# Four neighbouring nodes on a partition in the two node stages of a two-layer graph network

### What is the reference?

```python
def L0(h, src, dst, etype, norm, weight, w_comp, loop_weight, h_bias):
    W_rel = einsum('rb,bdf->rdf', w_comp, weight)
    agg = segment_sum(h[src] * norm, etype * N + dst)        # per relation and node
    return relu(einsum('rnd,rdf->nf', agg, W_rel) + h_bias + h @ loop_weight)

def L1(x, i, j, edge_attr, We, be, W1, b1, W2, b2, eps, gamma, beta):
    agg = segment_sum(x[j] + (edge_attr @ We + be), i)
    out = relu(((1 + eps) * x + agg) @ W1 + b1) @ W2 + b2
    return layernorm(out) * gamma + beta

x = layernorm(x + L0(x, src, dst, ...))
x = layernorm(x + L1(x, src, dst, edge_attr, ...))
```

### Which lines change?

A group of 512 nodes is laid out so that partition p holds nodes 4 p to 4 p + 3: a partition's four rows are one 2 KB piece in DRAM, for the loads of x and x1 and for the stores of x1 and out. Where nodes run along columns (of PSUM, or of the activations that serve as stationary operand), tile j now is every fourth column, from column j, so that the one-hot windows keep nodes in their natural order. In stage 3 the four products with `self_diag` write strided columns and all come ahead of the four window products. The last group is one transfer on 84 partitions, and the counts waited for follow.

```diff
--- before.py
+++ after.py
@@ -56,8 +56,8 @@
     NG = -(-N // GP)
     NT = NG * T
     LAST = (NG - 1) * GP
-    LAST_T = (N - LAST) // P
-    LAST_R = N - LAST - LAST_T * P
+    LAST_P = (N - LAST) // T
+    assert LAST_P * T == N - LAST
     EG = -(-E // GP)
     ET = EG * T
     EROWS = (ET + 1) * P
@@ -410,7 +410,7 @@
 
         def rows_count(k, u, before=0):
 
-            return before + 16 * (k + 1) + 16 * last(k, u)
+            return before + 16 * (k + 1)
 
         def groups_of(u):
 
@@ -418,7 +418,7 @@
 
         def nodes2(u):
 
-            return 16 * groups_of(u) + 16 * (u == (NG - 1) % U)
+            return 16 * groups_of(u)
 
         def stored_before(k, u, before=0):
 
@@ -426,15 +426,17 @@
 
         def stored2(s):
 
-            return 16 * (NG // 2 + s)
+            return 16 * len(range(s, NG, 2))
 
         def rows_and_tiles(dram, tiles, k, u):
 
             if last(k, u):
-                mid = LAST + LAST_T * P
-                return [(tiles_of(dram[LAST:mid, :]), tiles[:, 0:LAST_T, :]),
-                        (dram[mid:N, :], tiles[0:LAST_R, LAST_T, :])]
-            return [(tiles_of(dram[bass.ds(node0(k, u), GP), :]), tiles)]
+                return [(fours_of(dram[LAST:N, :]), tiles[0:LAST_P, :, :])]
+            return [(fours_of(dram[bass.ds(node0(k, u), GP), :]), tiles)]
+
+        def nodes_of(cols, j):
+
+            return cols.rearrange("f (p j) -> f p j", j=T)[:, :, j]
 
         def tiles_of(rows):
             return rows.rearrange("(j p) d -> p j d", p=P)
@@ -1344,7 +1346,7 @@
                     pe.wait_ge(nodes_loaded[u], rows_count(k, u))
                     need(pe, lhs2, i - 1)
                     for j in range(T):
-                        ins = pe.transpose(bank[0 + u % 2][:, j * P:(j + 1) * P], xin[:, u, j, :], ident[:, :])
+                        ins = pe.transpose(nodes_of(bank[0 + u % 2][:, :], j), xin[:, u, j, :], ident[:, :])
                     ins.then_inc(turned2, 1)
                 pk, pu, p, ok = node_group(k, u, 1)
                 if ok:
@@ -1366,7 +1368,7 @@
                     need(pe, y2, p - 1)
                     pe.wait_ge(act2, p + 1)
                     for j in range(T):
-                        ins = pe.transpose(bank[4 + s][:, j * P:(j + 1) * P], act_t[:, s, j * P:(j + 1) * P],
+                        ins = pe.transpose(bank[4 + s][:, j * P:(j + 1) * P], nodes_of(act_t[:, s, :], j),
                                            ident[:, :])
                     ins.then_inc(back2, 1)
 
@@ -1399,7 +1401,7 @@
                     pe.matmul(bank[6 + s][:, :], ones_row[0:96, :], b2_rows[0:96, :, :], start=True, stop=False,
                               skip_group_check=True)
                     for j in range(T):
-                        ins = pe.matmul(bank[6 + s][:, j * D:(j + 1) * D], act_t[:, s, j * P:(j + 1) * P],
+                        ins = pe.matmul(bank[6 + s][:, j * D:(j + 1) * D], nodes_of(act_t[:, s, :], j),
                                         w2_sb[:, :], start=False, stop=(j == T - 1), skip_group_check=True)
                     ins.then_inc(o3, 1)
                 pk, pu, p, ok = node_group(k, u, 13)
@@ -1418,10 +1420,11 @@
                     pe.wait_ge(nodes_loaded[pu], rows_count(pk, pu, nodes2(pu)))
                     pe.wait_ge(hot3, p + 1)
                     for j in range(T):
-                        pe.matmul(b[:, j * P:(j + 1) * P], xin[:, pu, j, :], self_diag[:, :],
-                                  start=True, stop=False, skip_group_check=True)
+                        pe.matmul(nodes_of(b[:, :], j), xin[:, pu, j, :], self_diag[:, :],
+                                  start=(j == 0), stop=False, skip_group_check=True)
+                    for j in range(T):
                         ins = pe.matmul(b[:, j * P:(j + 1) * P], mwin[:, pu, j, 0:D], hot[:, pu % 3, j, :],
-                                        start=False, stop=True, skip_group_check=True)
+                                        start=False, stop=(j == T - 1), skip_group_check=True)
                     ins.then_inc(sum3, 1)
                 pk, pu, p, ok = node_group(k, u, 2)
                 if ok:
```

### What did one profiled run look like?

The page is one execution under the profiler, slowest core; times in us unless marked ns, Lnnn a source line. Parts: engine busy times, 40 slices in busy tenths (PEclk is TensorE's granted clock), DMA queues, the critical chain, the costliest instruction groups (busy, mean ns, idle before and its releaser), DMA issues.

```text
span 1421.4 us, 35160 instructions
## 1 busy us (share of the span) xinstructions
PE 1240.9 (87%) x6715; PEld 835.0 (59%) x6715; DVE 1290.6 (91%) x5278; ACT 779.3 (55%) x2306; POOL 960.2 (68%) x1253
## 2 busy tenths in 40 slices
PE   0649999999999999698898989589999999999995
PEld 0514444444444444466666667368888888888874
DVE  3739999999999999699999999449999999999998
ACT  0014333433344333366666667338777777787876
POOL 3637777777777774567776777567677777776732
PEclk9879999999999999799999999679999999999997
DMA  2272332323333332599999999388988888899872
GB/s 54 39 107 71 81 75 69 82 71 73 76 69 80 75 68 61 150 269 260 261 260 258 269 262 242 94 198 231 231 230 226 227 232 223 223 233 230 227 207 64
DMA packets 430864, 229.70 MB, mean 162 GB/s; under 512 B 57470, under 2 KB 419935, under 8 KB 430816
## 3 DMA queue, kind: packets, MB, share of 16 engines
q1 hardware_dynamic: 257248, 123.06, 35.9%
q10 hardware_dynamic: 154752, 76.82, 18.6%
q0 software_dynamic: 18816, 29.33, 9.3%
HBM read 147.63 MB, written 81.46 MB: 161 GB/s over the span
## 4 chain that ended last, share of the span: by engine, by line


## 5 line engine op out<-in xcount | busy, mean ns | idle before, releaser
L1249 PE MATMUL bank<-basis_sb,xg_t 128*128 128x512 f32 x784 | 382.7, 610 | 27.3 <-DVE msgs L939 25.7
L1451 ACT ACTIVATE seeds<-bank,coef 128x128 f32<-128x128 f32 x588 | 166.9, 366 | 306.8 <-PE bank L1249 273.8
L1476 ACT ACTIVATE marks<-marks,shift,rstd 128x128 f32<-128x128 f32 x588 | 256.6, 487 | 28.5 <-DVE shift L1193 23.9
L761 POOL DMA_INDIRECT edge_rows<-edge_now,place_now x196 | 202.9, 1035 | 92.1 <-issue 46.7
L675 POOL DMA_INDIRECT xg<-in_x,src_now x196 | 203.5, 1039 | 79.5 <-POOL src_now L670 39.8
L781 POOL DMA_INDIRECT xg<-x_rows,xg x196 | 210.5, 1074 | 62.2 <-issue 47.7
L1249 PEld LDWEIGHTS bank<-basis_sb,xg_t 128*128 128x128 f32 x784 | 138.2, 191 | 165.8 <-issue 82.8
L939 DVE SCALAR_TENSOR_TENSOR msgs<-bank,coef,msgs 128x128 f32<-128x128 f32 x784 | 210.7, 335 | 0.7 <-PE bank L1249 0.7
L791 POOL TENSOR_TENSOR seeds<-marks,beta_sb 128x512 f32<-128x512 f32 x98 | 124.7, 1272 | 114.6 <-DVE shift L1193 107.8
L1074 DVE SCALAR_TENSOR_TENSOR marks<-count_up,group_start,marks 128x512 f32<-128x512 f32 x196 | 144.2, 736 | 15.0 <-DMA marks<-msg_rows 10.9
L1421 PEld LDWEIGHTS bank<-self_diag,marks 128*128 128x128 f32 x784 | 127.4, 193 | 46.4 <-issue 46.4
(11 more groups left out here) (171 smaller groups left out, 2447.6 us busy)
## 6 DMA issues: line engine op xcount, KB each, us to landing
marks<-msg_rows SPq DMA_DIRECT2D x392, 66.0 KB
marks<-sum_rows SPq DMA_DIRECT2D x392, 66.0 KB
marks<-in_x ACTq DMA_DIRECT2D x97, 256.0 KB
x_rows<-marks ACTq DMA_DIRECT2D x97, 256.0 KB
marks<-x_rows SPq DMA_DIRECT2D x97, 256.0 KB
out<-marks ACTq DMA_DIRECT2D x97, 256.0 KB
msg_rows<-msgs SPq DMA_DIRECT2D x49, 264.0 KB, 3.4
sum_rows<-xg SPq DMA_DIRECT2D x49, 264.0 KB, 3.8
```

The costliest lines, as they stand in the source:

```text
L761: pool.indirect_dma_start(out=edge_rows, out_offset=bass.IndirectOffsetOnAxis(ap=place_now[:, s, j:j + 1], axis=0), in_=edge_now[:, s, j, ...
L1249: pe.matmul((second_half[w] if half else first_half[j])[:, :], xg_t[:, u % 2, j * P:(j + 1) * P], basis_sb[:, 4 * half:4 * half + 4, :], s ...
L1451: ins = act.activation(seeds[:, j, b, :], first_half[j][:, b * D:(b + 1) * D], ACT.Copy, scale=coef[:, u, j, b:b + 1])
L1476: ins = act.activation(res[:, u % 2, j, :], y[:, ys, j, :], ACT.Identity, scale=rstd[:, m, 0, j:j + 1], bias=shift[:, m, 0, j:j + 1])
```

### What were the times without the change?

| | |
|---|---|
| time, median of 3 runs | 1425.68 us (1422.95 to 1425.94) |
| profiled execution's own time | 1423.25 us, span 1421.4 us |
| TensorE (PE) busy | 1240.9 us, 87% |
| VectorE (DVE) busy | 1290.6 us, 91% |
| ScalarE (ACT) busy | 779.3 us, 55% |
| GpSimd (POOL) busy | 960.2 us, 68% |
| DMA | 229.70 MB, 430864 packets, 419935 of them under 2 KB |
| mean granted TensorE clock | 0.964 of full speed |

### Faster or slower?

Slower: a run takes 4.7% more time than it did.

The changed kernel takes 1492.3 us (median; 1490.98 to 1493.36) against 1424.97 us for the kernel before, measured beside it: 67.3 us slower, a ratio of 1.0474 with a 95% interval of 1.0456 to 1.0492. The profiled execution spans 1489.2 us instead of 1421.4.

What follows compares the result with a forecast made beforehand. The prediction took VectorE to bound the first node stage and TensorE the second, with DMA hardly on the path. It summed 1425.7 - 2 - 2 = 1421.7 us and forecast 1421.5 us, range 1409 to 1440 us.

Steps and rivals of the forecast that it cites:

- uncertain step: Both node stages: TensorE reads and writes every fourth column at its present pace, so the stride adds nothing to the sum.
- the large price, 103 us: TensorE-bound second node stage: PSUM writes with a four-word step take twice as long, 1.05 us more in each of 98 groups.
- a small surcharge: TensorE's strided loads: they would cost a little more time, adding some 10 to 20 us to the kernel.
- its own rival: Second node stage: strided PSUM writes take twice as long, giving 1525 us; slower by over 0.2% had chance 0.29 overall.
- The first term of the sum: First node stage: lighter DMA queues give back VectorE's short waits for windows and ScalarE, about 2 us.
- The second term: Start of both node stages and the drain between and behind them: DMA latency there shrinks, estimated 2 us together.

### Why was the prediction wrong?

The prediction said 1421.5 us, a little faster, on the condition that TensorE reads and writes every fourth column at its present pace: its sum has no term for the stride. The kernel took 1492.3 us, against 1424.97 us before.

**The main cause.** In the second node stage TensorE sets the pace (298.85 of 300 us busy before), and there the second dense product takes the activations as its stationary operand, the one that weight loads bring into TensorE. Read with a step of four f32 columns, each of its weight loads took 330 ns instead of 192. Loads had followed each other about every 0.11 us, in step with the matmuls and hidden under them; the eight loads of a group of 512 nodes now take 1.94 us instead of 1.08 and the eight matmuls wait for them (1.92 us instead of 1.05). The period of a group grew from 4.79 to 5.59 us, over 86 periods 69 us. With this one operand put back and all else of the change kept, the kernel took 1421.9 us; with this one operand alone changed in the kernel before, it took 1493.81 us.

**The step that failed.** The step that failed is the cost of the strided weight loads, which the sum put at nothing. The prediction named the strided columns as its uncertain step, and read correctly from the timeline that there was almost no room under either the matmuls or their loads. It then put the large price, 103 us, on writing PSUM with a step, and gave strided loads "a small surcharge" of 10 to 20 us, for which it had no row. It was the reverse. Products that write every fourth column of PSUM kept their mean of 275 ns, and putting all the strided PSUM columns back changed nothing measurable (1423.42 us against 1421.9 us with them). The loads cost the 69 us. The size could have been bounded from the same rows: eight loads in 1.08 us with no slack mean that a load twice as long adds about 1 us to each group, some 90 us, and not 10 to 20. The price of 103 us also counted all 98 groups, but in the last 12 TensorE has slack: only 86 periods grew.

The range up to 1440 us failed for the same reason. It gave slower a chance of 0.29, and yet ended far below the 1525 us of its own rival and below what loads twice as long would cost.

**What held.** The gain without the strided loads was put at 4 us, and the kernel with that one operand put back gained 4.3 us (1421.9 against 1426.17 us beside it, ratio 0.9966, 0.995 to 0.9982). The pieces alone gave 2.8 us (0.9968 to 0.9988). The gain is small for the reason given: in the first node stage VectorE is busy 97 of 100 us with either layout and hardly waits for the queues, although the packets of x and x1 fell from 76178 to 21022 in 230 us and the DMA share from 0.98 to 0.93. The first term of the sum, 2 us from lighter queues in that stage, shows in the traces: from its first to its last back transpose it is 303.0, 303.4 and 303.5 us in the three kernels with 2 KB pieces and 304.8, 305.6, 305.7 and 306.7 us in the four with 512 B pieces, 2.4 us less on average (one trace each). The second term, 2 us for the starts and the drain, was worked out from no row, and only some 0.5 us of it shows: from the start of the last second dense product to the end it is 12.5 to 12.6 us against 12.8 to 13.3 us, and the pause between the node stages did not shrink (46.4 to 46.5 us against 45.2 to 46.5). That the sum came so close to 4.3 us is in part luck.

**Why only one of two strided loads cost.** The first node stage also reads its activations with this step, in four back transposes a group, and their loads grew too. The kernel before, and then the kernel after:

```profile
L1369 PEld LDWEIGHTS bank<-ident,act_t x392: 139/141/145, 589.4 to 894.2; 128*128 128x128 f32 x196
760.88 0.60 PE L1369 MATMUL bank<-ident,act_t 128*128 128x128 f32 x4
```

```profile
L1371 PEld LDWEIGHTS bank<-ident,act_t x392: 194/208/222, 588.5 to 892.0; 128*128 128x128 f32 x196
762.56 0.64 PE L1371 MATMUL bank<-ident,act_t 128*128 128x128 f32 x4
```

A load grew from 141 to 208 ns, but the four transposes of a group took only 0.04 us longer: a load of 208 ns still almost keeps up with matmuls every 0.11 us. Even if TensorE set the pace there, 0.04 us in each of 98 groups would be an estimated 4 us. And it does not: it is idle 10 of 100 us before and 7 after, and VectorE's pace was untouched. So the loads that cost 67 us differ in two ways from those that cost nothing: they outgrew what their matmuls cover, and TensorE had no slack.

**How far the cause goes.** In the kernel before with only the step of this operand changed, a step of two columns (two columns in each 16 byte piece of the partition's memory) took 196 ns a load and the kernel 1425.25 us, no change; a step of three took 261 ns and 1456.31 us; a step of four (a piece for each column) 330 ns and 1493.81 us. From a step of two on the load's time rises with the 16 byte pieces that its 128 columns touch, 64, 96 and 128 of them. The length of memory that they span rises alike, and no longer step was tried, so that the pieces are the reason is likely but not shown. The times agree with the Trainium skill's page SBUF — State Buffer, section Specifications (TRN2), which gives 16-byte cachelines that need at least two hits each for full bandwidth: with two columns in each piece the load stayed at 196 ns. The Trainium skill's page PSUM — Partial Sum Buffer, section Specifications (TRN2), says that any non-contiguous access pattern slows matmuls significantly; for f32 products of 128 columns written with a step of four the runs here show no such slowing (275 ns with and without the step), and the measurement decides. Other types and lengths were not tried.

### What carries over to other kernels?

When a layout moves a stride onto TensorE, ask which operand gets it and whether its weight loads have slack: compare the time of a row of loads with that of its matmuls in the timeline. f32 results with a step of four columns were free here and stationary operands with a step of two nearly so. With a step of four each of eight loads grew by 138 ns, and where TensorE set the pace every group took 0.80 us longer. A cheaper DMA layout is worth only what waits for DMA; here that was 3 us, and the stride that it put on TensorE cost about 70.

### What did the runs show that was not expected?

- A stationary f32 load of 128 columns for a product took 192, 196, 261 and 330 ns at steps of one, two, three and four columns: nearly free up to two, then about 67 ns for each further step. Its eight matmuls took 1.05, 1.10, 1.49 and 1.92 us.
- The loads of transposes with a step of four grew by 67 ns (141 to 208), half of the 138 ns of the loads of f32 products. The program's f32 product is two load and matmul instructions and the transpose one; why one load's surcharge differs was not tried.
- In the kernel before, most rows of six periods of the second node stage hold one of about 5.0 us, others of 4.73 and 4.8. With a load only 4 ns longer (step two) the first two dozen periods are an even 4.77 us and the later ones 4.77 to 4.87 us, with one exception; the mean of the first 86 is 4.81 us in both kernels, and the time is the same. Why the long periods come was not tried.
